# Attention kernel: a block's softmax sums in two product runs, three score banks in a ring, regular tile order

## The chip, the cores and the metric

The kernel runs on one core of one Trainium2 chip. Its engines are TensorE (PE, with its weight loads as PEld), VectorE (DVE), ScalarE (ACT), GpSimd (POOL) and the DMA queue that SyncE (SP) issues to. The metric is device time in microseconds (us): 3736.55 us, the median of 3 runs (3736.3 to 3737.51).

## The reference

Eight batches of 1024 rows with 512 features go through cross attention with 16 heads of 32 features, a residual sum, and a feed-forward layer with quantised weights and activations. The change touches the attention alone:

```python
qh = _split_heads(q @ Wq + bq, B)            # q = layernorm(x); k = v = ctx_1024
kh = _split_heads(k @ Wk + bk, B)
vh = _split_heads(v @ Wv + bv, B)
logits = jnp.einsum('bhqd,bhkd->bhqk', qh, kh) / jnp.sqrt(PROJ_DIM)      # PROJ_DIM = 32
tril = jnp.tril(jnp.ones((S, S)))
logits = logits + jnp.log(tril * 1e-09 + 1e-09)      # soft mask: log 2 more on and below the diagonal
attn = jax.nn.softmax(logits, axis=-1)
out = jnp.einsum('bhqk,bhkd->bhqd', attn, vh)
x = x + out.transpose(0, 2, 1, 3).reshape(B, S, D) @ Wo + bo
x = x + ffn(layernorm(x))
```

The mask hides nothing, so every query meets all 1024 keys.

## The kernel before, in words

Five stages run one after the other: `project`, `attend`, `merge`, `expand`, `contract`. Each engine has its own program, written out by hand in order; semaphores are the only ties between them, and an engine that waits holds up all that stands behind it in its program. `attend` takes from about 590 to 2550 us of the profile.

A *turn* (16) holds two groups of four heads of one batch; a *block* (64, four in a turn, `t` from 0 to 3) is one group of four heads and one half of the queries (512). Blocks with t 0 and 2 are called even here, t 1 and 3 odd. A block has four *pairs* (`p` 0 to 3); a pair is two of the eight key tiles of 128. The work for a block is:

- **Score tiles** (`make_scores`, L1005): 32 products of 128 queries by 512 keys, f16, for the row maxima of a *later* block (one block ahead for p 0 and 1, two for p 2 and 3). They go through a ring of two PSUM banks, `scores`. DVE takes the maximum of each (`maxima`, L889) and so frees its bank. In p 2 DVE combines them (L895), PE turns them (`turn_maxima`, L1012, between the two halves of a product run), DVE splits them into f16 rows (L902, L904), and SP stores them and loads them into the K/Q tile (L754, L756), before the block that uses them begins.
- **Transposed scores** (`make_scoresT`, L1025): for each of four heads `j` of a pair a *step* of two products, 128 keys by 512 queries, with the maxima in their contraction rows; on the diagonal (p 0 and 1 of even blocks, p 2 and 3 of odd ones) each has a product of 128 columns more for the mask (L1028). Two step buffers alternate.
- **Exponentials** on ACT (L977), 128x1024 for a step; `probT` holds two pairs.
- **Pair sums** on POOL (L853): for two heads at a time it adds the two key tiles of a pair.
- **PV run** (`pv`, L1035): eight f32 products in four 32-column groups, with the pair before. **Sums run** (`sums`, L1041): four f32 products of ones with the pair sums, into a bank of its own, `acc_sum`. There is one of each in a pair: tiles 0 and 1, step 0, tile 2, step 1, tile 3, PV run; tiles 4 and 5, step 2, tile 6, step 3, tile 7, sums run.

At a block's end ACT evacuates the outputs (L950) and the sums (L955). SP stores the sums and spreads them over 128 partitions (L738, L740), DVE takes reciprocals in p 3 after tile 1 (L910), SP stores and broadcasts them (L745, L749), and POOL normalises (L833).

Twice in a turn the next K/Q group is made ready: ACT scales and splits it in odd blocks (L945), POOL makes the low parts, the last one at the odd block's very end (L825), and SP then issues twelve loads of parts (`load_parts`, L729), two raw loads and one of V, and only then the even block's sums store. PE waits for the parts at p 2 of the even block.

Of the kernel before, what the change touches and what calls it, by code (L numbers as in the profile page):

```python
# [642 lines left out]
def attend(nc, s_mark, s_pe0, s_top, qT_s, kT_s, v_s, qkv_max, o_inv, ident_in, diag_in, tri_in, step_q, step_k, rows_s, sums_s, recip_s, oT_s):  # L643
# [14 lines left out]
    with ExitStack() as ctx:  # L658
# [13 lines left out]
        pair_sum = m.sb("pair_sum", [P, 2, 4, CH])  # L672
        oT = m.sb("oT", [P, 2, S])
        pv_out, sum_out = [m.sb(f"pv_out{o}", [P, CH]) for o in range(2)], m.sb("sum_out", [P, CH])
        some_sums, some_recips, recip = m.sb("some_sums", [P, 16]), m.sb("some_recips", [P, 16]), m.sb("recip", [P, CH])
# [5 lines left out]
        scores = m.ps("scores", [P, 2, CH])  # L681
        acc, acc_sum = m.ps("acc", [P, CH]), m.ps("acc_sum", [P, CH])
# [14 lines left out]
        s_raw = m.sem("evacuated")  # L697
        s_sd, s_ss = m.sem("sums_stored"), m.sem("sums_spread")
        s_rec = m.sem("reciprocal")
# [6 lines left out]
        def use(t, p, n):  # L706

            return FIRST + t * USES + p * 8 + n + (p == 3 or p == 2 and n >= 4)

# [6 lines left out]
        def _(sync):  # L716
# [55 lines left out]
            load_max_rows(0, 33 + 2, 0, 0)  # L772

            def turn(i, first, last):
                nxt, after = (i + 1) % TURNS, (i + 2) % TURNS
                for t in range(NB):
                    blk = i * NB + t
                    if t == 2:
# [3 lines left out]
                        if not last:  # L782
                            wait_apart(sync, s_pv, blk * 4 + 2)
                            load_v(0, nxt // 2, (nxt % 2) * 2)
# [5 lines left out]
                    if not (last and t == NB - 1):  # L790
                        load_max_rows(blk + 1, i * (NB * USES) + (use(t, 2, 4) + 2), (t + 1) % NB // 2, (t + 1) % 2)
                    store_recips(blk)
                    load_recips(blk)
                if not last:
# [14 lines left out]
            sync.wait_ge(s_in, (2 * TURNS + 2) * 32)  # L809
            for par in range(2):  # L810
                sync.wait_ge(s_o[par], TURNS * 16 + 16 * (par + 1))
                sync.wait_ge(s_v[par], TURNS * 16)
                sync.wait_ge(s_qk[par], (TURNS + 1 - par) * 12 * 16)

        @block.gpsimd
        def _(pool):
# [21 lines left out]
            pool.memset(pair_sum[:, 1, :, :], 1.0).then_inc(s_init, 1)  # L838
            pool.memset(pv_out[0][:, :], 0.0).then_inc(s_init, 1)
            pool.memset(recip[:, :], 0.0).then_inc(s_init, 1)  # L840
            low_part(1, 0)
            low_part(1, 1)
            pool.wait_ge(s_init, 4)
            for i in range(TURNS):
                for t in range(NB):
                    blk = i * NB + t
                    for p in range(4):
                        pair = blk * 4 + p
                        for j in (0, 2):
                            if j == 0:  # L850
                                pool.wait_ge(s_sum, pair + 1)
                            pool.wait_ge(s_exp, blk * 16 + (p * 4 + j + 4))
                            pool.tensor_tensor(pair_sum[:, p % 2, j:j + 2, :], probT[:, p % 2, j:j + 2, 0, :], probT[:, p % 2, j:j + 2, 1, :],  # L853
                                               ALU.add).then_inc(s_pre, 2)
                            if t % 2 == 1 and (p, j) in ((2, 0), (3, 2)):
                                low_part(i * 2 + (2 + t // 2), 0 if p == 2 else 1)
                        if p == 0:
# [5 lines left out]
        def _(dve):  # L863
            dve.sem_inc(s_red, 2)
# [20 lines left out]
            def maxima(base, u, par, j, n):  # L885


                dve.wait_ge(s_mx, base + (u + 1))
                dve.tensor_reduce(half_max[:, par, j * 4 + n // 2, n % 2:n % 2 + 1], scores[:, u % 2, :], axis=AX.X, op=ALU.max,  # L889
                                  negate=True).then_inc(s_red, 1)  # L890

            def combine(base, u, par):

                dve.wait_ge(s_red, base + (u + 2))
                dve.tensor_reduce(negmax[:, :], half_max[:, par, :, :], axis=AX.X, op=ALU.min).then_inc(s_cmb, 1)  # L895

            def split_max_rows(base, u, batch):
                rows = scores[0:16, u % 2, 0:P]
                dve.wait_ge(s_mx, base + (u + 1))
                if batch is not None:  # L900
                    dve.wait_ge(s_mr, batch * 16)
                dve.tensor_scalar(max_rows[:, 0, :], rows, 1 / MAX_ROW, None, ALU.mult).then_inc(s_mh, 1)  # L902
                dve.wait_ge(s_mh, 1 if batch is None else batch + 1)
                dve.scalar_tensor_tensor(max_rows[:, 1, :], rows, 1 / MAX_ROW, max_rows[:, 0, :], ALU.mult, ALU.subtract).then_inc(s_red, 1)  # L904

            def reciprocals(blk):
# [3 lines left out]
                dve.reciprocal(some_recips[:, :], some_sums[:, :]).then_inc(s_rec, 1)  # L910

            for head in range(4):
                for n in range(8):
                    maxima(0, head * 8 + n, 0, head, n)
            combine(0, 32, 0)
            split_max_rows(0, 32, None)
            for head in range(2):
                for n in range(8):
                    maxima(0, 33 + head * 8 + n, 1, head, n)
            for i in range(TURNS):  # L920
                for t in range(NB):
                    blk, base = i * NB + t, i * (NB * USES)
                    for p in range(4):
                        for n in range(8):
                            if p == 2 and n == 0:
                                combine(base, use(t, 2, 0), (t + 1) % 2)
                            maxima(base, use(t, p, n), (t + (p < 2)) % 2, (p + 2) % 4, n)
                            if p == 2 and n == 3:
# [795 lines left out]
```

## Time and profile before

| | |
|---|---|
| median of 3 runs | 3736.55 us |
| the profiled execution, its span | 3737.62 us, 3735.8 us |
| PE busy, share of the span | 3519.7 us, 94% |
| DVE, ACT, POOL busy | 2543.3, 2123.6, 1659.9 us |
| mean granted clock of TensorE | 0.974 |
| blocks of `attend`, from the first tile to the last sums run | 652.84 to 2532.15 us |

The span is the time from the first to the last instruction. A row of a timeline gives the start in us from the span's start, the length, the engine, the line, the instruction and its tiles; a bracket says how long the engine was idle before it and which instruction released it. Equal instructions that follow one another are merged into one row (x2), an f32 product shows as two instructions, and matmuls overlap, so a product's own length is longer than the distance to the next one.

### The profile page before, as it was taken

The page shows a single profiled execution, that of the slowest core. Times are in us where ns is not written, and L with a number is a line of the kernel's source. Part 1 is how long each engine was busy: PE and PEld are TensorE (multiplying, and loading weights), DVE is VectorE, ACT ScalarE, POOL GpSimd, SP SyncE. Part 2 cuts the span into 40 slices and gives each one's busy share as a digit, 9 for nine tenths or more (in the row PEclk, how much of TensorE's full clock was granted, in tenths as well). Part 3 has the DMA queues.
Part 4 walks back from the last instruction along what each step waited for, and adds up shares of the span by engine and source line. Part 5 has one row for each costly group of instructions (what it writes and reads, how often), then busy time and mean ns, then how long its engine had stood idle before and what let it go on. Part 6 is the DMA issues. An engine that isn't in the chain of part 4 may idle for free. (4 is left out here: it accounts for less than half of the span.)

```text
span 3735.8 us, 55200 instructions
## 1 busy us (share of the span) xinstructions
PE 3519.7 (94%) x19292; PEld 1339.5 (36%) x19292; DVE 2543.3 (68%) x4036; ACT 2123.6 (57%) x2469; POOL 1659.9 (44%) x813
## 2 busy tenths in 40 slices
PE   6999996999999999999999999996888999989999
PEld 3444441222322223222232222323443444434444
DVE  7787775777777777777777777775774444467775
ACT  3444431666666666666666666664664555465664
POOL 0000001777777777777777777776661111100000
PEclk8999996999999999999999999998998999989999
DMA  5454534122323233231322323225773454475653
GB/s 192 158 183 163 182 127 118 44 67 78 84 57 86 61 84 80 60 87 56 84 79 67 84 59 84 70 69 204 284 281 147 191 202 182 188 296 202 243 228 112
DMA packets 210974, 496.96 MB, mean 133 GB/s; under 512 B 37964, under 2 KB 71884, under 8 KB 184016
## 3 DMA queue, kind: packets, MB, share of 16 engines
q1 hardware_dynamic: 197748, 444.38, 36.1%
q10 hardware_dynamic: 13056, 50.33, 3.3%
q8 instruction: 105, 1.72, 0.2%
q14 instruction: 65, 0.53, 0.0%
HBM read 256.59 MB, written 186.14 MB: 119 GB/s over the span
## 5 line engine op out<-in xcount | busy, mean ns | idle before, releaser
L889 DVE TENSOR_REDUCE p_half_max<-p_scores 128x1 f32<-128x512 f32 x2096 | 1335.3, 685 | 508.4 <-PE p_scores L1005 492.9
L853 POOL TENSOR_TENSOR p_pair_sum<-p_probT 128x1024 f32<-128x1024 f32 x512 | 1203.8, 2351 | 499.7 <-ACT p_probT L977 499.6
L977 ACT ACTIVATE p_probT<-p_scoresT 128x1024 f32<-128x1024 f32 x1024 | 1008.0, 1023 | 591.7 <-PE p_scoresT L1028 299.3
L1005 PE MATMUL p_scores<-p_kq 96*128 96x512 f16 x2096 | 732.9, 390 | 68.3 <-DMA p_kq<-p_hi_lo 24.7
L1025 PE MATMUL p_scoresT<-p_kq 106*128 106x512 f16 x2048 | 642.5, 380 | 0.0
L1035 PE MATMUL p_acc<-p_probT,p_v 128*32 128x512 f32 x4112 | 507.1, 599 | 0.0
L1005 PEld LDWEIGHTS p_scores<-p_kq 96*128 96x128 f16 x2096 | 161.5, 97 | 832.9 <-DVE p_half_max L889 533.9
L1453 PE MATMUL p_acc<-p_hi,all_win 128*128 128x512 f16 x1024 | 389.7, 381 | 12.9 <-POOL p_lo L1358 12.9
L1453 PE MATMUL p_acc<-p_lo,all_win 128*128 128x512 f16 x1024 | 389.6, 380 | 0.0
L1404 DVE TENSOR_REDUCE p_high<-p_g 128x1 f32<-128x2048 f32 x64 | 146.3, 2286 | 246.6 <-ACT p_g L1435 246.6
L1435 ACT ACTIVATE p_g<-p_acc,p_b_in,p_alpha 128x512 f32<-128x512 f32 x256 | 193.6, 776 | 174.3 <-PE p_acc L1453 174.2
L1041 PE MATMUL p_acc_sum<-p_pair_sum,p_ones 128*32 128x512 f32 x2056 | 273.8, 605 | 0.6 <-POOL p_pair_sum L853 0.6
L1639 PE MATMUL p_acc<-all_wout,p_hi 128*128 128x512 f16 x1024 | 264.2, 381 | 9.8 <-DVE p_lo L1550 9.8
L1025 PEld LDWEIGHTS p_scoresT<-p_kq 106*128 106x128 f16 x2048 | 201.5, 98 | 183.3 <-issue 0.3
L1639 PE MATMUL p_acc<-all_wout,p_lo 128*128 128x512 f16 x1024 | 263.7, 380 | 0.0
L817 POOL MEMSET p_ones<- 128x128 f32 x1 | 0.2, 204 | 589.4 <-POOLq L115 589.4
L1358 POOL TENSOR_TENSOR p_lo<-p_raw,p_hi 128x2048 f16<-128x2048 f32 x17 | 69.3, 4077 | 384.2 <-ACT p_hi L1420 384.2
L1550 DVE SCALAR_TENSOR_TENSOR p_lo<-p_h,p_rel,p_hi 128x512 f16<-128x512 f32 x256 | 175.3, 748 | 87.2 <-ACT p_hi L1605 87.2
L1028 PE MATMUL p_scoresT<-p_tri,p_diag 128*128 128x128 f16 x1024 | 224.5, 219 | 0.0
L1601 ACT ACTIVATE p_h<-p_h 128x2048 f32<-128x2048 f32 x64 | 121.7, 1902 | 163.4 <-DVE p_y L1564 73.3
L1035 PEld LDWEIGHTS p_acc<-p_probT,p_v 128*32 128x32 f32 x4112 | 111.5, 109 | 186.3 <-issue 185.4
L1605 ACT ACTIVATE p_hi<-p_h,p_rel 128x512 f16<-128x512 f32 x256 | 163.8, 710 | 2.1
(187 smaller groups left out, 4257.3 us busy)
## 6 DMA issues: line engine op xcount, KB each, us to landing
h_s<-p_g SPq DMA_DIRECT2D x64, 1024.0 KB, 3.9
p_h<-h_s SPq DMA_DIRECT2D x64, 1024.0 KB, 8.2
p_kq<-p_hi_lo SPq DMA_DIRECT2D x396, 128.0 KB, 2.4
p_x<-x SPq DMA_DIRECT2D x33, 1024.0 KB, 8.1
p_oT<-oT_s SPq DMA_DIRECT2D x36, 512.0 KB, 4.5
p_raw<-kT_s SPq DMA_DIRECT2D x34, 512.0 KB, 4.5
p_raw<-qT_s SPq DMA_DIRECT2D x34, 512.0 KB, 5.5
p_raw<-xnT_s SPq DMA_DIRECT2D x17, 1024.0 KB, 6.8
```

Source lines behind the costliest of these rows:

```text
L853: pool.tensor_tensor(pair_sum[:, p % 2, j:j + 2, :], probT[:, p % 2, j:j + 2, 0, :], probT[:, p % 2, j:j + 2, 1, :], ALU.add).then_inc(s_p ...
L889: dve.tensor_reduce(half_max[:, par, j * 4 + n // 2, n % 2:n % 2 + 1], scores[:, u % 2, :], axis=AX.X, op=ALU.max, negate=True).then_inc(s ...
L977: act.activation(probT[:, p % 2, j, :, :], scoresT[:, j % 2, :, :], ACT.Exp).then_inc(s_exp, 1)
L1005: pe.matmul(scores[:, u % 2, :], kq[par][0:QK, 1, j, (t % 2 * 4 + qt) * P:(t % 2 * 4 + qt + 1) * P], kq[par][0:QK, 0, j, half * CH:(half + ...
L1025: last = pe.matmul(bank, kq[par][:, 0, j, kt * P:(kt + 1) * P], kq[par][:, 1, j, half * CH:(half + 1) * CH], start=True, stop=not diagonal)
L1028: last = pe.matmul(bank[:, (kt % 4) * P:(kt % 4 + 1) * P], diag16[:, :], tri[:, :], start=False, stop=True)
L1035: last = pe.matmul(acc[j * HD:(j + 1) * HD, :], v[par][:, 2 * p + k, j * HD:(j + 1) * HD], probT[:, p % 2, j, k, :], start=(p == 0 and k = ...
L1041: last = pe.matmul(acc_sum[j * HD:(j + 1) * HD, :], ones[:, 0:HD], pair_sum[:, p % 2, j, :], start=(p == 0), stop=(p == 3))
L1435: act.activation(g[:, p % 4, o % HP, :], acc[:, o % 8, :], ACT.Gelu, bias=bias[:, f:f + 1], scale=alpha[:, f:f + 1]).then_inc(s_g, 1)
L1453: last = pe.matmul(acc[:, o % 8, :], win16[:, k, f * P:(f + 1) * P], part[:, c, k, :], start=(k == 0 and part is hi), stop=(k == KD - 1 an ...
L1550: ins = dve.scalar_tensor_tensor(lo[:, p, f, :], h[:, slot, f, :], rel[:, p * HP + f:p * HP + f + 1], hi[:, p, f, :], ALU.mult, ALU.subtract)
L1639: last = pe.matmul(acc[:, c * 4 + t, :], part[:, p, f, t * P:(t + 1) * P], wout16[:, p * HP + f, :], start=(p == 0 and f == 0 and part is hi),
```

## The change

The bank `acc_sum` is given to the score ring: `scores` has three banks. The sums run is done twice in a block instead of four times, with eight products each, at p 1 and p 3 after tile 1, and its output takes a place in the ring: run 0 holds pairs 2 and 3 of the block before, run 1 pairs 0 and 1 of this block. `pair_sum` keeps four pairs. ACT evacuates each run from the ring (`evacuate_sums`), SP stores both halves, the second one after the block's reciprocals (`store_first_sums`), and DVE adds the two halves before the reciprocal. Tiles stand in the order tile, step, tile for each head; the PV run stands after head 2 (p 0, 2) or head 3 (p 1, 3). POOL normalises after p 1 instead of p 0. Tiles of blocks that don't exist (48), and the last turn's loads and splits, are left out.

```diff
-        pair_sum = m.sb("pair_sum", [P, 2, 4, CH])
+        pair_sum = m.sb("pair_sum", [P, 4, 4, CH])
-        scores = m.ps("scores", [P, 2, CH])
-        acc, acc_sum = m.ps("acc", [P, CH]), m.ps("acc_sum", [P, CH])
+        scores = m.ps("scores", [P, 3, CH])
+        acc = m.ps("acc", [P, CH])
...
+        place, by_dve = {}, [n + 1 for n in range(FIRST)]
+        for blk in range(BLOCKS + 1):
+            for p, n in ((p, n) for p in range(4) for n in range(8)):
+                if blk + 1 + p // 2 < BLOCKS:
+                    place[blk, "tile", p, n] = len(by_dve)
+                    by_dve.append(by_dve[-1] + 1)
+                if (p, n) == (2, 5) and blk + 1 < BLOCKS:
+                    place[blk, "maxima"] = len(by_dve)
+                    by_dve.append(by_dve[-1] + 1)
+                if p % 2 == 1 and n == 1 and blk * 4 + p < BLOCKS * 4 + 2:
+                    place[blk, "sums", p // 2] = len(by_dve)
+                    by_dve.append(by_dve[-1])
...
             def spread_sums(blk):
-                wait_apart(sync, s_raw, blk * 2 + 2)
-                sync.dma_start(sums_s, sum_out[0:P:HD, :]).then_inc(s_sd, 16)
-                wait_apart(sync, s_sd, blk * 16 + 32)
-                sync.dma_start(some_sums[:, :], sums_s.rearrange("j (a c) -> (j a) c", c=16)).then_inc(s_ss, 16)
+                wait_apart(sync, s_sums_out, blk * 2 + 1)
+                sync.dma_start(sums_s[1], sum_out[1][0:P:HD, :]).then_inc(s_sd[1], 16)
+                for o in range(2):
+                    wait_apart(sync, s_sd[o], blk * 16 + 16)
+                sync.dma_start(some_sums[:, :, :], sums_s.rearrange("o j (a c) -> (j a) o c", c=16)).then_inc(s_ss, 16)
+            def store_first_sums(blk):
+                wait_apart(sync, s_sums_out, blk * 2 + 2)
+                wait_apart(sync, s_ss, blk * 16 + 16)
+                sync.dma_start(sums_s[0], sum_out[0][0:P:HD, :]).then_inc(s_sd[0], 16)
...
             def reciprocals(blk):
                 dve.wait_ge(s_ss, blk * 16 + 16)
                 dve.sem_inc(s_mark, 1)
-                dve.reciprocal(some_recips[:, :], some_sums[:, :]).then_inc(s_rec, 1)
+                dve.tensor_tensor(all_sums[:, :], some_sums[:, 0, :], some_sums[:, 1, :], ALU.add).then_inc(s_added, 1)
+                dve.wait_ge(s_added, blk + 1)
+                dve.reciprocal(some_recips[:, :], all_sums[:, :]).then_inc(s_rec, 1)
...
+            def evacuate_sums(blk, o):
+                act.wait_ge(s_sum, blk * 2 + o + 1)
...
+                act.activation(sum_out[1 - o][:, :], scores[:, place[blk, "sums", o] % 3, :], ACT.Copy).then_inc(s_sums_out, 1)
...
-                            if step == 1:
-                                evacuate_pv(blk, t)
-                            if step == 3:
-                                evacuate_sums(blk)
+                            if step == 2:
+                                evacuate_pv(blk)
+                            if p % 2 == 1 and j == 0:
+                                evacuate_sums(blk, p // 2)
...
+            def bank_free(u):
+                if u - 3 in sums_at:
+                    pe.wait_ge(s_sums_out, sums_at[u - 3])
+                elif u >= 3:
+                    pe.wait_ge(s_red, by_dve[u - 3])
...
+                        for j in range(4):
+                            if needed:
+                                make_scores(place[blk, "tile", p, 2 * j], t + 1 + (p >= 2), (p + 2) % 4, 2 * j)
+                            make_scoresT(blk, t, p, j)
+                            if needed:
+                                make_scores(place[blk, "tile", p, 2 * j + 1], t + 1 + (p >= 2), (p + 2) % 4, 2 * j + 1)
+                            if p % 2 == 1 and j == 0:
+                                sums(blk, p // 2, blk * 16 + 8 * (p // 2) + 8)
+                            if j == (2 if p % 2 == 0 else 3):
...
+                                pv(v_par, last_p, 0)
+                                if p == 2 and blk + 1 < BLOCKS:
+                                    turn_maxima(place[blk, "maxima"], blk + 1)
+                                pv(v_par, last_p, 1).then_inc(s_pv, 1)
```

PE, a pair off the diagonal before (`p_scores` are tiles, `p_scoresT` steps, `p_acc` a PV run, `p_acc_sum` a sums run):

```order
L1005 MATMUL p_scores<-p_kq 128x512 x2
L1025 MATMUL p_scoresT<-p_kq 128x512 x2
L1005 MATMUL p_scores<-p_kq 128x512
L1025 MATMUL p_scoresT<-p_kq 128x512 x2
L1005 MATMUL p_scores<-p_kq 128x512
L1035 MATMUL p_acc<-p_probT,p_v 32x512 x8
L1005 MATMUL p_scores<-p_kq 128x512 x2
L1025 MATMUL p_scoresT<-p_kq 128x512 x2
L1005 MATMUL p_scores<-p_kq 128x512
L1025 MATMUL p_scoresT<-p_kq 128x512 x2
L1005 MATMUL p_scores<-p_kq 128x512
L1041 MATMUL p_acc_sum<-p_pair_sum,p_ones 32x512 x4
```

Each half of a pair has four tiles, two steps and a run. The same engine and place now, from tile 1 of an odd pair to its PV run (L1073 is the sums run):

```order
L1034 MATMUL p_scores<-p_kq 128x512
L1073 MATMUL p_scores<-p_pair_sum,p_ones 32x512 x8
L1034 MATMUL p_scores<-p_kq 128x512
L1053 MATMUL p_scoresT<-p_kq 128x512 x2
L1034 MATMUL p_scores<-p_kq 128x512 x2
L1053 MATMUL p_scoresT<-p_kq 128x512 x2
L1034 MATMUL p_scores<-p_kq 128x512 x2
L1053 MATMUL p_scoresT<-p_kq 128x512 x2
L1034 MATMUL p_scores<-p_kq 128x512
L1062 MATMUL p_acc<-p_probT,p_v 32x512 x8
```

Runs now stand behind six or four tiles in turn, and each has eight products. DVE, from the combined maxima of p 2 to p 3, before:

```order
L895 TENSOR_REDUCE p_negmax<-p_half_max 128x16
L889 TENSOR_REDUCE p_half_max<-p_scores 128x1 x4
L902 TENSOR_SCALAR p_max_rows<-p_scores 16x128
L904 SCALAR_TENSOR_TENSOR p_max_rows<-p_scores,p_max_rows 16x128
L889 TENSOR_REDUCE p_half_max<-p_scores 128x1 x6
L910 RECIPROCAL p_some_recips<-p_some_sums 128x16
```

and now:

```order
L914 TENSOR_REDUCE p_negmax<-p_half_max 128x16
L908 TENSOR_REDUCE p_half_max<-p_scores 128x1 x6
L921 TENSOR_SCALAR p_max_rows<-p_scores 16x128
L923 SCALAR_TENSOR_TENSOR p_max_rows<-p_scores,p_max_rows 16x128
L908 TENSOR_REDUCE p_half_max<-p_scores 128x1 x4
L929 TENSOR_TENSOR p_all_sums<-p_some_sums 128x16
L931 RECIPROCAL p_some_recips<-p_all_sums 128x16
```

The split of the maxima comes two tiles later, and an addition of two SBUF operands stands ahead of the reciprocal. SP, from the end of an odd block to the reciprocals' store of an even one, now:

```order
L766 DMA p_recip<-recip_s 128x1x512
L757 DMA sums_s<-p_sum_out 4x512
L739 DMA p_kq<-p_hi_lo 32x2x1024 x12
L733 DMA p_raw<-kT_s 128x1024
L733 DMA p_raw<-qT_s 128x1024
L743 DMA p_v<-v_s 128x8x128
L748 DMA sums_s<-p_sum_out 4x512
L751 DMA p_some_sums<-sums_s 128x2x16
L771 DMA rows_s<-p_max_rows 16x2x128
L773 DMA p_kq<-rows_s 2x4x512
L762 DMA recip_s<-p_some_recips 128x16
```

Only the store at L757 is new; the sums store of the even block (L748) stands, as before, behind the twelve loads of parts, the raw loads and V.

## Rows read from the trace of the kernel before

**Rows 1.** Windows, one stretch of the loop: engines' busy time, granted clock, DMA share.

```profile
1400.00:1500.00 100.00, 97.73 (x614) 30.19 (x616) 72.71 (x126) 63.63 (x68) 75.92 (x35) 1.00 0.31 82
```

**Rows 2.** Waits, 700 to 2300 us: total us, times, longest us.

```profile
PEld p_scores L1005 <- DVE p_half_max L889: 432.3, 845, 0.8
PE p_scores L1005 <- DMA p_kq<-p_hi_lo: 4.3, 9, 0.9
```

**Rows 3.** Timeline of PE, one pair off the diagonal: start, us, instructions.

```profile
1501.43 0.60 PE L1005 MATMUL p_scores<-p_kq 96*128 96x512 f16 x2
1501.88 0.60 PE L1025 MATMUL p_scoresT<-p_kq 106*128 106x512 f16 x2
1502.61 0.39 PE L1005 MATMUL p_scores<-p_kq 96*128 96x512 f16 x1
1502.84 0.60 PE L1025 MATMUL p_scoresT<-p_kq 106*128 106x512 f16 x2
1503.27 0.38 PE L1005 MATMUL p_scores<-p_kq 96*128 96x512 f16 x1
1503.58 1.06 PE L1041 MATMUL p_acc_sum<-p_pair_sum,p_ones 128*32 128x512 f32 x8
1504.58 0.60 PE L1005 MATMUL p_scores<-p_kq 96*128 96x512 f16 x2
...
1506.72 1.92 PE L1035 MATMUL p_acc<-p_probT,p_v 128*32 128x512 f32 x16
1508.58 0.60 PE L1005 MATMUL p_scores<-p_kq 96*128 96x512 f16 x2
```

**Rows 4.** Timeline of DVE, that pair's first maxima.

```profile
1501.86 2.52 DVE L889 TENSOR_REDUCE p_half_max<-p_scores 128x1 f32<-128x512 f32 x4 [1.42 <-PE p_scores L1005]
```

**Rows 5.** Lines by form, 700 to 2300 us.

```profile
L889 DVE TENSOR_REDUCE p_half_max<-p_scores 128x1 f32<-128x512 f32 x1744 | 1110.5, 685 | 413.0 <-PE p_scores L1005 401.5
L853 POOL TENSOR_TENSOR p_pair_sum<-p_probT 128x1024 f32<-128x1024 f32 x436 | 1025.1, 2351 | 397.6 <-ACT p_probT L977 397.6
```

**Rows 6.** Timeline of ACT, same pair and the next block.

```profile
1502.57 1.98 ACT L977 ACTIVATE p_probT<-p_scoresT 128x1024 f32<-128x1024 f32 x2 [2.02 <-PE p_scoresT L1025]
...
1508.72 0.69 ACT L950 ACTIVATE p_pv_out<-p_acc,p_sc 128x512 f32<-128x512 f32 x1 [1.02 <-PE p_acc L1035]
```

**Rows 7.** Timelines: PE, POOL, SP and DVE around one load of K/Q parts; the next load.

```profile
1475.03 0.61 PE L1005 MATMUL p_scores<-p_kq 96*128 96x512 f16 x2
...
1477.46 2.13 POOL L825 TENSOR_TENSOR p_hi_lo<-p_scaled,p_hi_lo 128x1024 f16<-128x1024 f32 x1
...
1479.69 8.58 SPq L729 DMA_DIRECT2D p_kq<-p_hi_lo  x12
...
1490.09 0.60 PE L1005 MATMUL p_scores<-p_kq 96*128 96x512 f16 x2 [0.21 <-DMA p_kq<-p_hi_lo]
...
1499.07 0.24 DVE L910 RECIPROCAL p_some_recips<-p_some_sums 128x16 f32<-128x16 f32 x1
...
1538.50 7.79 SPq L729 DMA_DIRECT2D p_kq<-p_hi_lo  x12
...
1554.13 0.34 SPq L740 DMA_DIRECT2D p_some_sums<-sums_s  x1
```

**Rows 8.** Instructions of one line, L1222 (DVE): ns min/median/max.

```profile
L1222 DVE SCALAR_TENSOR_TENSOR p_shift<-p_mv,p_rstd x64: 159/434/1173, 2570.5 to 2794.6; 128x1 f32<-128x1 f32 x64
```

**Rows 9.** Timelines of POOL and DVE around that line's slowest case.

```profile
2572.55 2.28 POOL L1173 TENSOR_TENSOR p_lo<-p_oT,p_hi 128x512 f16<-128x512 f32 x2 [1.46 <-ACT p_hi L1239]
...
2573.67 1.17 DVE L1222 SCALAR_TENSOR_TENSOR p_shift<-p_mv,p_rstd 128x1 f32<-128x1 f32 x1
```

**Rows 10.** Timelines of PE and DVE: first tiles, loop's start, loop's end.

```profile
615.19 22.19 DVE L889 TENSOR_REDUCE p_half_max<-p_scores 128x1 f32<-128x512 f32 x32 [17.96 <-PE p_scores L1005]
...
652.84 1.03 PE L1005 MATMUL p_scores<-p_kq 96*128 96x512 f16 x2
...
2532.15 1.92 PE L1035 MATMUL p_acc<-p_probT,p_v 128*32 128x512 f32 x16
```

More of the change, by code:

```diff
@@ L703, in attend @@
         block = ctx.enter_context(nc.Block())
-        def use(t, p, n):
-            return FIRST + t * USES + p * 8 + n + (p == 3 or p == 2 and n >= 4)
+        place, by_dve = {}, [n + 1 for n in range(FIRST)]
[10 more added lines that the diff above has]
+                    by_dve.append(by_dve[-1])
+        sums_at = {u: key[0] * 2 + key[2] + 1 for key, u in place.items() if key[1] == "sums"}
         def wait_apart(eng, sem, count):
@@ L777, in turn @@
                     blk = i * NB + t
-                    if t == 2:
+                    if t == 2 and not last:
                         wait_apart(sync, s_st, i * (16 * NB) + 32)
@@ L789, in turn @@
                         store_oT(i, 0, blk + 2)
-                    if not (last and t == NB - 1):
-                        load_max_rows(blk + 1, i * (NB * USES) + (use(t, 2, 4) + 2), (t + 1) % NB // 2, (t + 1) % 2)
+                    if last and t < NB - 1:
+                        load_max_rows(blk + 1, by_dve[place[blk, "maxima"]], (t + 1) % NB // 2, (t + 1) % 2)
+                    if not last:
+                        load_max_rows(blk + 1, i * (NB * 33) + by_dve[place[t, "maxima"]], (t + 1) % NB // 2, (t + 1) % 2)
                     store_recips(blk)
                     load_recips(blk)
+                    store_first_sums(blk)
                 if not last:
@@ L909, in reciprocals @@
                 dve.sem_inc(s_mark, 1)
-                dve.reciprocal(some_recips[:, :], some_sums[:, :]).then_inc(s_rec, 1)
+                dve.tensor_tensor(all_sums[:, :], some_sums[:, 0, :], some_sums[:, 1, :], ALU.add).then_inc(s_added, 1)
+                dve.wait_ge(s_added, blk + 1)
+                dve.reciprocal(some_recips[:, :], all_sums[:, :]).then_inc(s_rec, 1)
             for head in range(4):
                 for n in range(8):
-                    maxima(0, head * 8 + n, 0, head, n)
-            combine(0, 32, 0)
-            split_max_rows(0, 32, None)
+                    maxima(head * 8 + n, 0, head, n)
+            combine(32, 0)
+            split_max_rows(32, 0)
             for head in range(2):
                 for n in range(8):
[L919 to L928, printed above, removed]
-                                split_max_rows(base, use(t, 2, 3) + 1, blk + 1)
-                            if p == 3 and n == 1:
-                                reciprocals(blk)
-            reciprocals(TURNS * NB)
+                    maxima(33 + head * 8 + n, 1, head, n)
+            for blk in range(BLOCKS):
+                for p in range(4):
+                    if p == 2 and blk + 1 < BLOCKS:
+                        combine(by_dve[place[blk, "tile", 1, 7]], (blk + 1) % 2)
+                    for n in range(8):
+                        if blk + 1 + p // 2 < BLOCKS:
+                            maxima(place[blk, "tile", p, n], (blk + (p < 2)) % 2, (p + 2) % 4, n)
+                        if p == 2 and n == 5 and blk + 1 < BLOCKS:
+                            split_max_rows(place[blk, "maxima"], blk + 1)
+                        if p == 3 and n == 1:
+                            reciprocals(blk)
+            reciprocals(BLOCKS)
         @block.scalar
@@ L989, in _ @@
                                 split(n, p // 2, p % 2)
-            evacuate_pv(TURNS * NB, 0)
-            evacuate_sums(TURNS * NB)
+            evacuate_pv(BLOCKS)
+            evacuate_sums(BLOCKS, 0)
         @block.tensor
@@ L1028, in make_scoresT @@
                         last = pe.matmul(bank[:, (kt % 4) * P:(kt % 4 + 1) * P], diag16[:, :], tri[:, :], start=False, stop=True)
-                if 1 in tiles:
-                    last.then_inc(s_st, 1)
+                last.then_inc(s_st, 1)
             def pv(par, p, k):
@@ L1037, in pv, with sums @@
                 return last
-            def sums(p):
-                for j in range(4):
-                    last = pe.matmul(acc_sum[j * HD:(j + 1) * HD, :], ones[:, 0:HD], pair_sum[:, p % 2, j, :],
-                                     start=(p == 0), stop=(p == 3))
-                return last
+            def sums(blk, o, done):
+                u = place[blk, "sums", o]
+                pe.wait_ge(s_pre, done)
+                bank_free(u)
+                for p in (2 - 2 * o, 3 - 2 * o):
+                    for j in range(4):
+                        last = pe.matmul(scores[j * HD:(j + 1) * HD, u % 3, :], ones[:, 0:HD], pair_sum[:, p, j, :],
+                                         start=(p % 2 == 0), stop=(p % 2 == 1))
+                last.then_inc(s_sum, 1)
             pe.wait_ge(s_qk[0], 12 * 16)
```

164 lines of the change are left out of this document (70 added, 94 removed).

## The prediction

> **What bounds it now.** I read the windows over the span first: in the blocks' loop PE is busy 97.7 us of 100 at a granted clock of 1.00 (2.4 GHz) and DVE 72.7 [rows 1]. That row alone would say that PE is full. The waits say otherwise: PE's tiles wait for DVE's maxima 845 times [rows 2]; so I read one pair on PE's timeline, by the distances between starts [rows 3]. Two tiles take 0.45 (1501.43 to 1501.88), so 0.22 each; a step of two products 0.43 (1502.84 to 1503.27). The third tile starts at 1.18 after the first, though the first step ends at 0.88: 0.30 idle. Sums run: from the end of the tile before it (1503.49) to the next tile (1504.58) 1.09; PV run 1.95 (0.09 ahead, then 1506.72 to 1508.58). So four products cost 0.86 and every run 0.23 more. The half with a sums run is 0.88 + 0.30 + 0.23 + 0.43 + 0.22 + 1.09 = 3.15 (row: 1501.43 to 1504.58), the one with a PV run 4.01 (row: 4.00).
>
> The 0.30 is the ring's: the maximum starts 0.43 after its tile (1501.86) [rows 4]; four take 2.52 and one 0.685 [rows 4, 5], so they follow each other by 0.61; and the third tile starts 0.06 after the first maximum's end. With two banks tile n waits for maximum n-2: 0.43 + 0.69 + 0.06 = 1.18. PE waits so eight times a block.
>
> By the rows, 8 x (0.30 + 0.23) = 4.2 us of a block's 29.4 (1879.3 us from 652.84 to 2532.15 over 64 blocks, below) are no products. The Trainium skill, Perfetto Trace Analysis, opening note, says that matmul busy time is a bad metric because matmuls are pipelined. By the busy share at most 2.3% of the loop, 43 us, could go; by the starts 4.2 x 64 = 270 us are there. This trace agrees with the note.
>
> **The change, part by part.** *Runs.* Six instead of eight in a block; the products stay: 2 x 0.23 = 0.46 us less.
>
> *Ring.* I walk two pairs off the diagonal, each tile waiting for the maximum three places back. Behind a run DVE is idle. Group of six (tile, step, tile three times): tiles at 0, 0.65, 0.87, 1.52; the fifth wants 1.74 but needs maximum 2, which runs 1.08 to 1.77, so 1.83; the last ends at 2.70. DVE finishes during the run that follows (6 x 0.61 + 0.50 = 4.2 < 2.70 + 1.95). Group of four: 4 x 0.22 + 2 x 0.43 = 1.74, no wait. A pair of pairs is 6, PV, 4, sums, 6, PV: 2 x 2.70 + 1.74 + 3 x 1.95 = 12.99, against 2 x 7.15 = 14.30. On the diagonal each step is 0.11 longer (two products of a quarter of 512 columns): groups 2.94 and 1.96, together 13.69; before, part of that hid in the idle 0.30. Turning the maxima: 0.21 (two f32 passes, 128 columns, twice). A block: 12.99 + 13.69 + 0.21 = 26.9.
>
> *New ties.* Step j waits for the exponential two steps before: it starts 0.26 after its step and takes 1.0 [rows 6], so it ends at 1.93 and step 2 wants 2.05: nothing, by 0.1. The sums hold a ring place until ACT has copied them: a copy starts 0.14 after the tile behind the run and takes at most 0.69 (1508.72 against 1508.58) [rows 3, 6]; bank free at 0.89, wanted at 0.87: nothing. If ACT were late by x, PE would lose x twice a block. POOL has less slack: eight sums of 2.35 [rows 5], one normalise and two low parts of 2.13 [rows 7] are 24.4 in an odd block of 26.9: it keeps up.
>
> *What is late next: the K/Q parts.* They are needed at p 2 of even blocks. Before: block starts at 1475.03, POOL's last low part ends 4.56 later (1479.59), SP issues twelve loads in 8.58, PE starts p 2 at 1490.09, 10.5 after the low part, having waited 0.21 [rows 7]. Where the issue takes 7.79 (1538.50) I take 9.7. PE waited in 9 of that stretch's 27 loads (1600 us, one in 58.7), 4.3 us [rows 2], so a third are slow; mean 10.0. None of this gets faster. The low part follows the last exponential of the odd block. That now stands behind evacuation, one exponential, split and two exponentials after p 3's sums run: about 5.0 against 4.9 for PE's rest of the block; so low part at 4.7, parts at 14.7. PE now wants p 2 at 13.69: it waits 1.0 in an even block. Thirty loads remain of thirty-two.
>
> *What is late next: the reciprocals.* Behind the same loads stands the sums store; in the slow load DVE got its reciprocal at 1499.07, 19.4 after the issue began; in the faster one SP could issue the spread 15.6 after (1554.13) [rows 7]. With p 3 starting at 5.73 after the parts (2.70 + 1.95 + 0.21 + 0.87), the sums arrive between 0.3 and 3.25 after p 3's start. Until its sixth tile, at 4.3, PE doesn't need the next maximum (tile 5 needs the one of tile 2, and the sums run lies before that).
>
> *The addition.* It is a DVE instruction with two SBUF operands beside a busy POOL. Line L1222 is such a one, on one column: 159 ns at least, 1173 at most [rows 8]; the slowest began at 2573.67 and ended at 2574.84, when POOL's instruction ended (2574.83) [rows 9]. So the addition costs between 0.16 and 0.16 + 2.35. In even blocks POOL adds p 2's last heads from about 1.1 to 3.5 after p 3's start (the last step ends 5.5 after the parts, its exponential 1.25 later, then 2.35); so the addition ends by 3.5, the reciprocal by 3.85, tile 2's maximum starts then instead of 3.24, and the 0.6 falls through to tile 6: 0.6 a block. In odd blocks the sums wait for DVE, the low part ends 0.5 after the addition asks, and nothing is lost. The Trainium skill, SBUF — State Buffer, section Who interferes with whom, says that a DVE instruction with two SBUF inputs contends with a GpSimd instruction that reads SBUF, as one holds the shared port for its whole length. By that rule at its worst, a whole pair sum each time, the rival below comes out; rows 8 and 9 agree with it.
>
> *Ends.* The first 48 tiles come at 0.69 each (22.19 for 32) [rows 10], at half clock, and would go at DVE's 0.61: 3.9 less; four dummy products less, about 1. Blocks 62 and 63 have 48 tiles fewer and no load: 13.69, and then POOL sets the end: thirteen pair sums, 30.5, follow; 44.2 for both, against 58.7. The last sums run is longer by 0.86.
>
> **The sum.** Even block 14.7 + 12.99 + 0.21 + 0.6 = 28.5, odd 26.9: 55.4 for two, against 58.7. Blocks 0 and 1: 53.8; thirty twos: 1662; the last: 44.2. Loop 1760 instead of 1879.3 [rows 10]: 119.3 less; ends 4.9 less and 0.9 more: 123 less. The profiled execution took 3737.62 (span 3735.8), 1.1 above the median: 3614, as a median 3613.
>
> **Rivals.**
> 1. *No new wait*: parts earlier by a microsecond, POOL between two instructions when DVE adds. Then 1.6 x 30 = 48 us less: 3565. For it: POOL idles 397 us of 1600 [rows 5], and the exponentials' order may leave it earlier. Against: the loads' 7.8 to 8.6 are SP's own.
> 2. *DVE behind POOL*: each addition waits for a whole pair sum. Odd blocks lose 1.3, even ones 2.0 instead of 0.6: 31 x 1.3 + 30 x 1.4 = 82 more, 3695. For it: POOL's instructions follow one another without a gap around p 3. Against: the longest of 64 waits on L1222 was no longer than one instruction's rest.
> 3. *PE is full*: only its idle 2.3% (43) and the 48 tiles (10.6) go: 3683. For it: rows 1. Against: rows 3.
> 4. *Slower*: DVE stands at the reciprocal until the even block's sums have come back through SP, and everything behind it stands too. The rows put that at 3.25 after p 3's start at worst. Each us beyond 3.5 costs PE one; the 123 us, over thirty loads 4.1 each, are lost from 7.6 on, if the small store lies behind raw loads and V for 4.4 us longer than at worst now. At 8 it is 3748. Against: the loads end no later than before, counted from their issue.
>
> **Chances.** Forecast 55% (own range 3590 to 3640), no new wait 17%, DVE behind POOL 12%, PE full 10%, slower 6%. The range for 8 in 10 reaches into rivals 1 and 2: 3550 to 3695. A change under 0.2% (7.5 us) can't be told from none. Faster: all but the last and a sliver, 0.93; same 0.01; slower 0.06.
>
> **What would show it.** PE's starts: tiles of a group of six at 0, 0.65, 0.87, 1.52, 1.8; runs 1.95 apart from tile to tile; blocks of 26.9 (odd) and 28.5 (even); PE waiting for the parts about 1 us in nearly every even block; additions of 0.2 to 2.4 us that end with a POOL instruction; loop's first maxima 0.61 apart. The forecast is wrong if even and odd blocks are equally long, if steps wait for exponentials, or if tile 4 behind a sums run waits for ACT.

## The result

The changed kernel takes **3637.95 us** (median of 4 runs, 3636.28 to 3638.79), the kernel before 3736.85 beside it: ratio **0.9735, 95% interval 0.9718 to 0.9752**. That is 98.9 us less, where 123 were forecast; against the forecast of 3613 the time is 25 us longer. It lies inside the range and inside the forecast's own range, which reached up to 3640.

### The profile page after: what moved, and what is told of

It reads as the page before. It is cut to its first block and busy times, and to the rows that moved or that the text cites. A ratio compares the mean times of both kernels' runs of the same rounds, so it can differ in the third digit from the quotient of the medians.

```text
span 3634.5 us, 55525 instructions
## 1 busy us (share of the span) xinstructions
PE 3416.4 (94%) x19242; PEld 1385.1 (38%) x19242; DVE 2542.5 (70%) x4050; ACT 2150.0 (59%) x2525; POOL 1657.3 (46%) x810
## 5 line engine op out<-in xcount | busy, mean ns | idle before, releaser
L908 DVE TENSOR_REDUCE p_half_max<-p_scores 128x1 f32<-128x512 f32 x2048 | 1283.3, 683 | 390.3 <-PE p_scores L1034 375.3
L1034 PE MATMUL p_scores<-p_kq 96*128 96x512 f16 x2048 | 705.8, 388 | 62.2 <-DMA p_kq<-p_hi_lo 54.2
L1034 PEld LDWEIGHTS p_scores<-p_kq 96*128 96x128 f16 x2048 | 191.0, 97 | 643.6 <-DVE p_half_max L908 357.6
L1073 PE MATMUL p_scores<-p_pair_sum,p_ones 128*32 128x512 f32 x2064 | 248.2, 597 | 1.1 <-POOL p_pair_sum L874 0.5
```

Source lines behind the costliest of these rows:

```text
L1034: pe.matmul(scores[:, u % 3, :], kq[par][0:QK, 1, j, (t % 2 * 4 + qt) * P:(t % 2 * 4 + qt + 1) * P], kq[par][0:QK, 0, j, half * CH:(half + ...
L1073: last = pe.matmul(scores[j * HD:(j + 1) * HD, u % 3, :], ones[:, 0:HD], pair_sum[:, p, j, :], start=(p % 2 == 0), stop=(p % 2 == 1))
```

## The profile after

The profiled execution took 3636.28 us (span 3634.5). Windows over the stretch of [rows 1] (stretch, length, busy time of PE, PEld, DVE, ACT and POOL, granted clock, DMA share, GB/s):

```profile
1400.00:1500.00 100.00, 96.97 (x646) 33.95 (x646) 75.94 (x131) 70.63 (x76) 80.30 (x37) 1.00 0.28 72
```

The lines by form that answer to [rows 5]:

```profile
L908 DVE TENSOR_REDUCE p_half_max<-p_scores 128x1 f32<-128x512 f32 x1832 | 1148.8, 683 | 339.2 <-PE p_scores L1034 325.4
L874 POOL TENSOR_TENSOR p_pair_sum<-p_probT 128x1024 f32<-128x1024 f32 x458 | 1078.9, 2361 | 334.3 <-ACT p_probT L1000 334.3
```

And the waits that answer to [rows 2], 700 to 2300 us:

```profile
PEld p_scores L1034 <- DVE p_half_max L908: 308.3, 512, 1.5
...
PE p_scores L1034 <- DMA p_kq<-p_hi_lo: 32.8, 29, 2.3
...
DVE p_all_sums L929 <- DMA p_some_sums<-sums_s: 13.2, 22, 2.5
PEld p_scores L1034 <- ACT p_sum_out L978: 13.1, 57, 0.2
```

PE's busy share has not risen (96.97 against 97.73), though the same stretch now holds more work: 1832 maxima in 1600 us instead of 1744. The tiles' wait for DVE is down from 845 to 512 times, and the wait for the K/Q parts, 4.3 us before, is 32.8: it comes in every load, as the prediction said, 29 of 29.

**The walk.** PE through a pair off the diagonal, from the first tile behind a PV run (answers to [rows 3]):

```profile
1458.21 0.39 PE L1034 MATMUL p_scores<-p_kq 96*128 96x512 f16 x1
1458.44 0.60 PE L1053 MATMUL p_scoresT<-p_kq 106*128 106x512 f16 x2
1458.88 0.59 PE L1034 MATMUL p_scores<-p_kq 96*128 96x512 f16 x2
1459.31 0.60 PE L1053 MATMUL p_scoresT<-p_kq 106*128 106x512 f16 x2
1459.74 0.69 PE L1034 MATMUL p_scores<-p_kq 96*128 96x512 f16 x2
1460.27 0.60 PE L1053 MATMUL p_scoresT<-p_kq 106*128 106x512 f16 x2
1460.70 0.38 PE L1034 MATMUL p_scores<-p_kq 96*128 96x512 f16 x1
1461.01 1.92 PE L1062 MATMUL p_acc<-p_probT,p_v 128*32 128x512 f32 x16
1462.87 0.39 PE L1034 MATMUL p_scores<-p_kq 96*128 96x512 f16 x1
...
1464.78 1.92 PE L1073 MATMUL p_scores<-p_pair_sum,p_ones 128*32 128x512 f32 x16
1466.64 0.39 PE L1034 MATMUL p_scores<-p_kq 96*128 96x512 f16 x1
```

The fourth tile starts 1.53 after the first (1459.74), the fifth 0.22 before the step at 1460.27, so at 1.84; from the first tile to the first tile behind the run are 4.66. The walk had 1.52, 1.83 and 4.65. The group of four with its sums run takes 3.77 (1462.87 to 1466.64) instead of 3.69: the run starts 0.39 after its last tile, and not 0.31 as the PV run does. On the diagonal a group of six with its run takes 4.92 (4.89 forecast).

**The parts.** The load behind block 29, whose last tiles end at 1485.27, and one late in the loop; the timelines of POOL, SP and PE (answer to [rows 7]):

```profile
1487.73 2.13 POOL L846 TENSOR_TENSOR p_hi_lo<-p_scaled,p_hi_lo 128x1024 f16<-128x1024 f32 x1
1489.95 7.79 SPq L739 DMA_DIRECT2D p_kq<-p_hi_lo  x12
1501.38 0.61 PE L1034 MATMUL p_scores<-p_kq 96*128 96x512 f16 x1 [2.27 <-DMA p_kq<-p_hi_lo]
...
2161.99 2.13 POOL L846 TENSOR_TENSOR p_hi_lo<-p_scaled,p_hi_lo 128x1024 f16<-128x1024 f32 x1
2164.21 7.78 SPq L739 DMA_DIRECT2D p_kq<-p_hi_lo  x12
2173.79 0.39 PE L1034 MATMUL p_scores<-p_kq 96*128 96x512 f16 x1 [0.43 <-DMA p_kq<-p_hi_lo]
```

The low part ends 4.6 after the block's start (1489.86; forecast 4.7). PE reaches p 2 at 1499.11 and stands 2.27 us; in the second load it stands 0.43. The thirty waits run from 0.39 to 2.27, 34.8 us together, 1.16 in the mean; 13 of them are 0.39 to 0.47, the other 17 0.71 to 2.27. Issue alone doesn't tell them apart: 7.79 and 7.78 here. The DMA queues, from each load's issue to the end of its wait, do (queue, kind, packets, MB, share):

```profile
q1 hardware_dynamic: 1068, 2.00, 75.2%
q8 instruction: 1, 0.02, 0.7%
...
q1 hardware_dynamic: 964, 1.59, 76.6%
```

During the first load one packet of 16 KB is moved on the queue whose kind the profile calls instruction (q8), during the second none. This tells all thirty apart. I take the time from the low part's end to the landing of the last of the twelve loads: where such a packet starts within 9.6 us of the low part's end (16 loads) it is 10.28 to 11.48 us, elsewhere (14) 9.60 to 9.92. In the kernel before it was 10.45 to 10.99 in 11 loads with a packet and 9.60 to 9.75 in 20 without. This is read from the traces; no run moved these packets alone.

**The clock.** Windows around that long wait, and around one of 2.19 us that ended at 1782.26:

```profile
1498.00:1501.00 3.00, 1.11 (x12) 0.13 (x4) 0.58 (x2) 0.16 (x1) 3.00 (x3) 1.00 0.74 184
1501.00:1504.00 3.00, 2.62 (x7) 0.97 (x8) 1.39 (x3) 1.02 (x1) 1.21 (x1) 0.54 0.78 229
1504.00:1508.00 4.00, 4.00 (x15) 1.02 (x14) 2.57 (x4) 2.05 (x2) 2.17 (x1) 0.50 0.46 142
1508.00:1512.00 4.00, 3.99 (x30) 1.37 (x29) 2.75 (x6) 1.70 (x2) 0.72 (x2) 0.99 0.05 6
...
1780.00:1784.00 4.00, 1.81 (x12) 0.69 (x8) 1.31 (x3) 0.80 (x1) 3.18 (x2) 1.00 0.74 221
1784.00:1788.00 4.00, 4.00 (x28) 1.32 (x28) 3.38 (x8) 2.06 (x3) 2.37 (x1) 1.00 0.60 177
```

The granted clock falls to 0.50 (1.2 GHz) behind the first wait, where PE had done nothing for 2.27 us, and is back some 7 us later; behind the second it stays at 1.00. From the wait's end to the turning of the maxima PE takes 6.83 instead of 3.68. This happened behind three of the thirty waits (1.89, 1.93 and 2.27 us) and cost 6.3 us together. In the kernel before, every window of 300 us from 700 to 2500 shows 1.00.

**The addition.** POOL and DVE around p 3 of an even block (answers to [rows 8, 9]), and an odd block's addition:

```profile
724.14 2.38 POOL L874 TENSOR_TENSOR p_pair_sum<-p_probT 128x1024 f32<-128x1024 f32 x1 [1.52 <-ACT p_probT L1000]
724.94 1.61 DVE L929 TENSOR_TENSOR p_all_sums<-p_some_sums 128x16 f32<-128x16 f32 x1
726.59 0.25 DVE L931 RECIPROCAL p_some_recips<-p_all_sums 128x16 f32<-128x16 f32 x1
...
752.06 0.20 DVE L929 TENSOR_TENSOR p_all_sums<-p_some_sums 128x16 f32<-128x16 f32 x1
```

The addition starts at 724.94 and ends at 726.55, when POOL's pair sum, begun before it, ends (726.52); in the odd block it takes 0.20. So it is all through the loop: 0.78 to 1.61 in even blocks, but 0.18 in two where the sums came over 2 us late; 0.20 in odd ones up to block 59. From the sums run to the PV run of p 3, even blocks take 5.09 in the mean and 5.02 at least, where other groups of this kind take 4.65: 0.37 of PE's time in each, 0.6 forecast. The other 0.07 of the mean comes from blocks 24 and 44, where DVE waited 2.47 and 2.14 us for the sums and PE lost 1.13 and 0.79 more.

## Where the 25 us stayed

Sums over the profiled executions, by PE's rows (first and last row of the loop, which answer to [rows 10], below):

```profile
646.61 0.61 PE L1034 MATMUL p_scores<-p_kq 96*128 96x512 f16 x1
...
2433.53 1.92 PE L1073 MATMUL p_scores<-p_pair_sum,p_ones 128*32 128x512 f32 x16 [0.53 <-POOL p_pair_sum L874]
```

| term | forecast | measured | difference |
|---|---|---|---|
| two blocks, thirty times | 30 x 55.4 | 30 x 56.0 (even 28.93, odd 27.07) | +18 |
| blocks 0 and 1 | 53.8 | 56.3 | +2.5 |
| blocks 62 and 63 | 44.2 | 50.6 | +6.4 |
| ahead of the loop | 4.9 less | 6.2 less | -1.3 |
| last sums run and what follows | 0.9 more | 2.7 less | -3.6 |

Blocks are counted from first tile to first tile. Together 22 us; the rest to 25 is that this execution lay 1.7 below its median and the one of before 1.1 above. Block 0 is the long one of the first two (29.28): its first pair takes 7.77 where other even blocks take 5.92, as it starts at half clock and its third step waits 1.05 for an exponential. In the last term, 2.5 of the 3.6 are a slip in the forecast: the 2532.15 that it takes for the loop's end before [rows 10] is the start of the last PV run, and the last sums run starts 2.51 later:

```profile
2534.66 1.07 PE L1041 MATMUL p_acc_sum<-p_pair_sum,p_ones 128*32 128x512 f32 x8 [0.58 <-POOL p_pair_sum L853]
```

From there on both kernels take 1201 us, so the 0.86 more for the longer run doesn't show. In the last blocks neither PE nor POOL is full: without tiles PE's third step behind a run waits for an exponential, and POOL too stands between its sums (rows of PE and POOL in block 63):

```profile
2416.92 0.61 PE L1053 MATMUL p_scoresT<-p_kq 106*128 106x512 f16 x2 [0.74 <-ACT p_probT L1000]
2410.95 2.37 POOL L874 TENSOR_TENSOR p_pair_sum<-p_probT 128x1024 f32<-128x1024 f32 x1 [0.46 <-ACT p_probT L1000]
2414.19 2.36 POOL L874 TENSOR_TENSOR p_pair_sum<-p_probT 128x1024 f32<-128x1024 f32 x1 [0.88 <-ACT p_probT L1000]
```

The forecast had POOL's sums follow one another without a gap there.

## The experiments

The theory: what is missing in the loop is the late parts (with the clock they cost) and the addition's wait for POOL; the gain itself is the third bank and the fewer runs. The rivals: the loads or DVE's order would be late in any case; PE is full.

**1. The parts earlier.** ACT's fourth split and POOL's second low part one place forward:

```diff
+        EARLY = ((0, 1), (1, 1), (2, 1), (2, 2))
...
-                            if t % 2 == 1 and i + 1 < TURNS and (p, j) in ((2, 0), (3, 2)):
+                            if t % 2 == 1 and i + 1 < TURNS and (p, j) in ((2, 0), (3, 0)):
...
-                            if t % 2 == 1 and j == 1 and i + 1 < TURNS:
+                            if t % 2 == 1 and (p, j) in EARLY and i + 1 < TURNS:
...
-                                split(n, p // 2, p % 2)
+                                split(n, *divmod(EARLY.index((p, j)), 2))
```

> ACT's fourth split (high part of the queries) stands in p 2 after head 2 instead of p 3, and POOL's second low part behind the first pair sum of p 3 instead of the second, so that the twelve loads of K/Q parts can start about 2.8 us earlier. Theory A (PE stands in even blocks because the parts land late: 1.16 us of wait and 0.2 us of half clock on average over 30 loads, even blocks 28.93 us, 27.5 without): the wait goes, even blocks take 27.5, the kernel 3596 us (3590 to 3605), and the granted clock stays at 1.00 through the loop. Theory B (the loads take longer when they fall beside other transfers, or POOL and ACT are late in the odd block): half of it or nothing, 3615 to 3638. Theory C (PE is full and any wait only moves): 3638.

3590.45 us (3586.52 to 3592.11), ratio to before 0.9614 (0.9601 to 0.9628). No wait for the parts is left; even blocks take 27.43 (odd 27.08). Its windows:

```profile
700.00:1000.00 300.00, 298.86 (x1965) 104.43 (x1964) 240.37 (x408) 213.93 (x230) 243.45 (x111) 1.00 0.32 85
1000.00:1300.00 300.00, 298.66 (x1956) 103.65 (x1955) 240.03 (x409) 217.67 (x234) 242.83 (x110) 1.00 0.28 76
```

PE is busy 298.7 to 298.9 of 300 at 1.00 in all five such windows from 700 to 2200. It is theory A: 1.5 us of each even block hung on the parts (the clock's share and that of blocks 24 and 44 included), 45 in all, where the prediction had 1.0. The additions still take 1.6 in even blocks, now without waiting for the sums.

**2. The addition over one operand.**

```diff
-                dve.tensor_tensor(all_sums[:, :], some_sums[:, 0, :], some_sums[:, 1, :], ALU.add).then_inc(s_added, 1)
+                dve.tensor_reduce(all_sums[:, :], some_sums.rearrange("p o c -> p c o"), axis=AX.X, op=ALU.add).then_inc(s_added, 1)
```

> The addition of the two sum halves is a reduction over one SBUF operand instead of an addition of two; the loads are as in the changed kernel. Theory A (the addition waits for the end of a POOL instruction because it reads two SBUF operands; it takes 0.8 to 1.6 us in even blocks and costs PE 0.4 there): the instruction takes 0.3 us at most in every block, the stretch from p 3's sums run to its PV run in even blocks falls from 5.09 to about 4.7, and the kernel takes 3626 us (3622 to 3632). Theory B (DVE is late because the sums come late through SP, whatever the form): the instruction is short but the stretch stays at 5.0, 3636 to 3640. Theory C (every small DVE instruction beside POOL takes so long): it stays at 1 to 1.6 us, 3638.

3625.62 us (3619.09 to 3632.90), ratio 0.9713 (0.9700 to 0.9727). DVE's line, 700 to 2300 us:

```profile
L929 DVE TENSOR_REDUCE p_all_sums<-p_some_sums 128x16 f32<-128x32 f32 x57 | 10.4, 182 | 15.2 <-DMA p_some_sums<-sums_s 15.2
```

It takes 0.18 in every block, beside the same POOL, and even blocks take 28.44 instead of 28.93, though DVE waits for the sums as before (15.2 against 13.2). That speaks for theory A, and so does the stretch from p 3's sums run to its PV run: 4.65 at least and 4.76 in the mean, where it was 5.02 and 5.09. By the time alone the interval overlaps that of the changed kernel, and a part of the 0.49 is that the clock fell twice and not three times; the third experiment is free of both.

**3. Both.**

> The earlier low part and the reduction together. If the two losses are separate: 3584 us (3576 to 3594), even blocks 27.1 us. If the addition only matters where the parts are late: the same as the earlier low part alone.

**3576.91 us** (3576.09 to 3581.06), ratio 0.9580 (0.9567 to 0.9593), apart from the first experiment's interval. Even blocks take 27.06 now, as long as odd ones (27.07): against experiment 1 the addition gives back 0.37 in each. The two losses add up: 61 us, of them 47.5 and 13.5. This is the fastest of all versions, and what the first rival asked for (3565).

**4. A ring of two banks.**

```diff
-        scores = m.ps("scores", [P, 3, CH])
+        scores = m.ps("scores", [P, 2, CH])
...
-                if u - 3 in sums_at:
-                    pe.wait_ge(s_sums_out, sums_at[u - 3])
-                elif u >= 3:
-                    pe.wait_ge(s_red, by_dve[u - 3])
+                if u - 2 in sums_at:
+                    pe.wait_ge(s_sums_out, sums_at[u - 2])
+                elif u >= 2:
+                    pe.wait_ge(s_red, by_dve[u - 2])
```

> The changed kernel with a ring of two score banks instead of three (a tile waits for the maximum two places back); the six runs a block, the order and the loads are as in the changed kernel. Theory A (the third bank hides DVE's turnaround): the walk by starts gives 30.8 us for every block; the wait for parts and the addition disappear behind it, two blocks take 61.7 instead of 56.0, the kernel 3800 us (3775 to 3830), slower than the kernel before, since its tile order asks more of a ring of two. Theory B (PE is full, the ring only moves idle time about): 3638 to 3660. Theory C (the gain is from the merged runs; the ring gives a third of it): about 3680.

3808.43 us (3804.79 to 3809.72), ratio 1.0191 (1.0176 to 1.0207); two blocks 61.36 against the walk's 61.7. PE through a group of six:

```profile
1429.60 0.39 PE L1034 MATMUL p_scores<-p_kq 96*128 96x512 f16 x1
1429.83 0.60 PE L1053 MATMUL p_scoresT<-p_kq 106*128 106x512 f16 x2
1430.38 0.79 PE L1034 MATMUL p_scores<-p_kq 96*128 96x512 f16 x2
1431.00 0.60 PE L1053 MATMUL p_scoresT<-p_kq 106*128 106x512 f16 x2
1431.56 0.39 PE L1034 MATMUL p_scores<-p_kq 96*128 96x512 f16 x1
1432.15 0.39 PE L1034 MATMUL p_scores<-p_kq 96*128 96x512 f16 x1 [0.21 <-DVE p_half_max L908]
...
1433.12 1.92 PE L1062 MATMUL p_acc<-p_probT,p_v 128*32 128x512 f32 x16
```

The fourth and fifth tile start 1.96 and 2.55 after the first, not 1.53 and 1.84, and the group takes 3.52 up to its run, not 2.80. With six runs and the new order but two banks the kernel is slower than before: the third bank is what the rest of the change stands on. PE is not full (theory B would have 3660 at most).

**5. The PV run cut in two**, its first four products behind head 1:

```diff
-                            if j == (2 if p % 2 == 0 else 3):
+                            if j == 1:
...
                                 pv(v_par, last_p, 0)
+                            if j == (2 if p % 2 == 0 else 3):
                                 if p == 2 and blk + 1 < BLOCKS:
                                     turn_maxima(place[blk, "maxima"], blk + 1)
                                 pv(v_par, last_p, 1).then_inc(s_pv, 1)
```

> Each PV run is cut in two runs of four f32 products, the first behind head 1, the second where the run stood: four runs more in a block, no product more. Theory A (every run costs 0.23 us beside its products): the walk by starts gives 27.7 instead of 27.0 for a block without other waits (four times 0.23, less what the ring no longer idles); of it even blocks get back up to 0.4 in the wait for parts: 3672 to 3684 us. Theory B (a run's first products hide in what goes before, the 0.23 is an end effect of reading the rows): 3638, or up to 10 less since DVE gets more even gaps.

3639.17 us (3635.79 to 3640.82), ratio 0.9745 (0.9730 to 0.9760): as the changed kernel, which is theory B's number. But PE's waits in it say something else:

```profile
PE p_scores L1034 <- DMA p_kq<-p_hi_lo: 13.0, 13, 1.6
```

Sixteen of the loads were no longer waited for. A slower PE finds the parts there, so this run couldn't tell the theories apart.

**6. The same cut on the version of experiment 3**, where there is no such wait.

> The PV runs cut in two, as in the experiment before, but on the version with the earlier low part and the reduction, where no wait for parts can give the time back. Theory A (a run costs 0.23 beside its products; the walk gives 0.74 for four more in a block, since the ring idles less): two blocks 55.6 instead of 54.13, the kernel 3622 us (3610 to 3636). Theory B (runs cost nothing, and the split one was as fast as the changed kernel for that reason): 3577 to 3585.

3620.39 us (3617.45 to 3624.71), ratio 0.9691 (0.9677 to 0.9704): 43.5 us more than without the cut; two blocks 55.66 against 54.13. 1.53 for eight runs more is 0.19 each, and the walk (0.23 less what the ring gives back) had 0.185. So a run has its price, and in experiment 5 it was given back. Two blocks take 56.18 there against 56.00 in the changed kernel: of the 1.53, even blocks got back about 0.7 in the wait for the parts, 0.2 because the clock fell behind none of the waits, and 0.4 because the additions, mostly 0.9 to 1.6 us long as before, cost PE nothing (from p 3's sums run to the first half of its PV run it takes 2.83, as in experiment 6).

**7. The parts later.** POOL's second low part behind the first pair sum of the even block:

```diff
-                            if t % 2 == 1 and i + 1 < TURNS and (p, j) in ((2, 0), (3, 2)):
-                                low_part(i * 2 + (2 + t // 2), 0 if p == 2 else 1)
+                            if t % 2 == 1 and i + 1 < TURNS and (p, j) == (2, 0):
+                                low_part(i * 2 + (2 + t // 2), 0)
+                            if t % 2 == 0 and 0 < blk < BLOCKS - 2 and (p, j) == (0, 0):
+                                low_part(i * 2 + (1 + t // 2), 1)
```

> The changed kernel with POOL's second low part behind the first pair sum of the even block instead of the last one of the odd block, so that the loads start 4.0 us later. Theory A (PE loses what the parts are late, and its granted clock falls to half after the longer of these waits, as it did in 3 of 30 here, at 3.2 us each at most): waits of 4.4 to 6.3 us, 120 us more by the wait alone, with the clock's loss in most loads 3790 to 3850. Theory B (the clock's drops have nothing to do with the length of the wait): 3 in 30 again, 3755 to 3765. Theory C (the loads take less time when they start later, beside fewer transfers): under 3740.

3774.31 us (3771.03 to 3782.49), ratio 1.0105 (1.0090 to 1.0121), below theory A's span and above B's. One of its waits on PE's timeline, the low part behind which the load started (that block starts at 1489.69), and the clock in windows around the wait:

```profile
1495.23 2.14 POOL L846 TENSOR_TENSOR p_hi_lo<-p_scaled,p_hi_lo 128x1024 f16<-128x1024 f32 x1
...
1508.23 0.61 PE L1036 MATMUL p_scores<-p_kq 96*128 96x512 f16 x1 [4.70 <-DMA p_kq<-p_hi_lo]
```

```profile
1504.00:1508.00 4.00, 0.00 (x0) 0.00 (x0) 0.00 (x0) 0.00 (x0) 2.64 (x2) 0.75 0.86 189
1508.00:1511.00 3.00, 2.77 (x7) 1.03 (x8) 1.53 (x3) 1.02 (x1) 0.00 (x0) 0.50 0.90 244
1511.00:1514.00 3.00, 3.00 (x14) 0.86 (x13) 2.43 (x4) 1.90 (x2) 1.31 (x1) 0.70 0.88 283
1514.00:1516.00 2.00, 2.00 (x18) 0.73 (x14) 0.90 (x3) 0.15 (x1) 1.06 (x1) 1.00 0.08 8
```

The waits are 3.48 to 4.70 (3.85 in the mean, 2.7 more), where 4.4 to 6.3 were expected. The loads started 3.1 later and not 4.0: the low part ends 7.7 after the block's start (here at 1497.37), in the changed kernel 4.6. The other 0.4 is theory C in a small part: from the low part's end to the last landing the loads take 9.98 in the mean instead of 10.36. As many of them have an instruction packet as in the changed kernel (16), but in 9 it falls into the first us, and 8 of these take 9.71 to 10.33, one 10.82. Behind 28 of the 30 PE ran at the lower clock for a while, 2.2 us a load in the mean, 67 us together; the two without were waits of 3.54 and 3.57. So the drops do come with the waits, more surely with longer ones, which speaks for theory A's mechanism; its price was too high.

## Why the prediction was right, and where it was off

**Right.** The mechanism and its sign. The third bank and the runs were priced by the starts, not by the busy share: two blocks without new waits came to 53.8 in the walk and take 54.1 in experiment 3. The ring's price holds (experiment 4: two blocks of 61.36 where the walk had 61.7), and so does a run's (6). What the new order of the tiles and the 48 tiles left out are worth by themselves, no run shows. The parts were named as what is late next, in every even block, and the low part's place was right within 0.1. Steps don't wait for exponentials in the loop, and the tiles' waits for ACT's copy of the sums were 0.2 at most (13.1 us of weight loads' waits in 57); PE lost nothing by these: in experiment 3 a sums run and the group behind it take 4.65, as the walk has it without a wait. That the additions end with a POOL instruction, and that odd blocks lose nothing by it, is seen.

**Off, by terms.**
- *The parts: 1.0 forecast, 1.5 measured* (15 us). The step that failed is the load's length: "a third are slow; mean 10.0". PE reaches p 2 at 13.85 after the block's start, waits 1.16, and the low part ends at 4.6: a mean of 10.4. By the starts this wait costs 1.23 (p 2 starts at 15.01, in experiment 1 at 13.78). Before, PE came 10.3 after the low part and 9 of 27 loads were later than that; now 16 of 30 are. The forecast put the slow ones down to SP's longer issue and kept their share. The traces tie them to the instruction packets: these now fall into 16 of 30 loads instead of 11 of 31, and such a load takes 10.98 in the mean instead of 10.66, also where its issue is as short as any (7.79 in the first load above). Why they fall there more often is open. On top came 0.21 for the clock, for which the prediction had no term, and 0.07 for the late sums of blocks 24 and 44.
- *The walk: 53.8 forecast, 54.1 measured* (10 us): 0.03 in each group on the diagonal, 0.08 where the odd block's sums run starts late.
- *The addition: 0.6 forecast, 0.37 measured* (7 us back).
- *The last two blocks: 6.4 us*, because the rest was costed as POOL's alone.
- *Blocks 0 and 1: 2.5 us*, mostly because the walk of the loop's middle was taken for its start.
- *Behind the loop: 3.6 us back*, of them 2.5 by the slip with the loop's end. So misses in both directions lie in the 25 us.

**The rivals.** *No new wait* is experiment 3, 3577 where 3565 was worked out; the changed kernel isn't it. *DVE behind POOL* has the right mechanism and the wrong price. The Trainium skill, SBUF — State Buffer, section Who interferes with whom, says that a DVE instruction with two SBUF inputs contends with a GpSimd instruction that reads SBUF; the traces agree, as the one-operand form took 0.18 where the other took up to 1.61. But PE lost 0.4, not 2.0, since six tiles' slack lies between. *PE is full*: the changed kernel and experiment 3 are faster than its 3683, and experiment 4 shows PE waiting for the ring. *Slower*: DVE waited for the sums 2.5 us at most, and PE lost by it in two blocks alone.

## What to carry to other kernels

Read a bound engine by the distances between its starts, not by its busy share, and a ring by its turnaround. When a stage gets shorter, what feeds it at a fixed time becomes late: give it more lead in the same edit, and don't count on it staying as fast as it was: look at what else its queues move in that time. And where waits give back what an edit costs, an experiment that shows no change has to be repeated without them.

## What was not expected of the hardware

PE's granted clock fell from 1.00 to 0.50 behind idle times of 1.89, 1.93 and 2.27 us, in 3 of the 9 waits of 1.85 us or more, behind none of the 21 shorter ones, and behind 28 of 30 waits of 3.48 to 4.70 in experiment 7; in experiment 2 behind 2 of the 7 waits of 1.84 to 2.19. A wait of a few us can so cost up to 3.2 us more than its length. What decides between two waits of like length stays open.

One packet of 16 KB on the instruction queue, moved during a load of parts (1.5 MB), goes with a landing that is 1.0 us later before and 1.3 us later now (means of 10.66 and 10.98, against 9.66 without one).
